# Attention with heads of 16: the products of transposed probabilities with V in one block per sequence, with four buffers for transposed probabilities

### What does this kernel compute?

```python
# L1_attn: banded self-attention            # L1_xattn: keys and values from the context
q, k, v = split(x @ Wqkv)                   # q from x @ Wq + bq; k, v from ctx @ Wk + bk, ctx @ Wv + bv
attn = softmax(mask(einsum('bhqd,bhkd->bhqk', q, k) * 16 ** -0.5))     # mask: |i - j| <= 8, first one only
out = einsum('bhqk,bhkd->bhqd', attn, v)    # heads of 16
x = layernorm(x + concat_heads(out) @ Wo + bo)
```

### Which lines change?

In TensorE's list, the products with V of the four quads of a sequence B, which stood one quad per step (steps 4B+3 to 4B+6), now stand together in step 4B+6. In that step the order is scores, output projection, fill, the sixteen products, then the transposes of quad 4B+4; in the other steps the order is scores, transposes, "zb", fill. The output projection moves ahead of the transposes. The transposed probabilities get four buffers in place of two, in another place of SBUF. On ScalarE the copy of the finished sums ("ze") stands one step later; VectorE's list is the same as before.

```diff
-    N.PT = m.place("nPT", [P, 2, QH, S], F32)
+    N.PT = Region(nc, r1.start + 44 * KB, 8 * KB).place("nPT", [P, 4, QH, S], F32)
+    m.at += 4 * KB
...
         for n in range(N_STEPS):
-            order += n_quad("s", n) + n_seq("zt", n, 9) + n_quad("t", n, 2) + n_quad("pv", n, 3)
-            order += n_seq("zb", n, 7) + n_seq("o", n, 10) + n_fill_of(n) + n_following(n)
+            order += n_quad("s", n) + n_seq("zt", n, 9) + n_seq("o", n, 10)
+            if (n - 6) % 4 == 0:
+                order += n_fill_of(n) + [("pv", 4 * B + q) for _, B in n_seq("pv", n, 6) for q in range(4)] + n_quad("t", n, 2)
+            else:
+                order += n_quad("t", n, 2) + n_seq("zb", n, 7) + n_fill_of(n)
+            order += n_following(n)
         return order
...
-            order += n_seq("ze", n, 5) + n_seq("zt", n, 8) + n_fill_of(n) + (later if n < NQUADS - 1 else [])
+            order += n_seq("ze", n, 6) + n_seq("zt", n, 8) + n_fill_of(n) + (later if n < NQUADS - 1 else [])
...
-                                        N.PT[:, n % 2, i, :], start=True, stop=True)
+                                        N.PT[:, n % 4, i, :], start=True, stop=True)
...
-            nc.scalar.activation(N.PT[:, n % 2, :, :].rearrange("p a b -> p (a b)"), ps[:, TB[n % 2], :],
+            nc.scalar.activation(N.PT[:, n % 4, :, :].rearrange("p a b -> p (a b)"), ps[:, TB[n % 2], :],
...
-                    nc.vector.tensor_copy(N.PT[:, i % 2, :, :].rearrange("p a b -> p (a b)"), ps[:, TB[i % 2], :]).then_inc(s["pt_even"], 1)
+                    nc.vector.tensor_copy(N.PT[:, i % 4, :, :].rearrange("p a b -> p (a b)"), ps[:, TB[i % 2], :]).then_inc(s["pt_even"], 1)
```

### Where does the old version spend its time?

How to read it: one execution, slowest core, us unless ns; L and a number is a source line. 1 busy time by engine, 2 the same in 40 slices (tenths; PEclk the granted TensorE clock), 3 DMA queues, 4 the chain that set the end, 5 groups by cost and what they waited for, 6 DMA issues and landing times.

```text
span 1543.5 us, 28590 instructions
## 1 busy us (share of the span) xinstructions
PE 1508.3 (98%) x11018; PEld 1311.6 (85%) x11018; DVE 994.8 (64%) x2129; ACT 728.1 (47%) x1878; POOL 204.7 (13%) x217
## 2 busy tenths in 40 slices
PE   7999999899999999999899999999999999999997
PEld 7998998789999999988788877777777889999997
DVE  6777777864554545577666567788887464444546
ACT  4665666622222222223233367788885444444443
POOL 1322232310000000000200033212221300000001
PEclk9999999999999999999999999999999999999999
DMA  6000100011000101000000367679760000000001
GB/s 220 1 15 1 42 2 1 29 40 42 26 29 27 53 27 39 26 10 35 1 14 1 52 100 119 80 103 114 125 99 28 4 25 28 28 27 27 27 0 54
DMA packets 43480, 66.50 MB, mean 43 GB/s; under 512 B 4592, under 2 KB 34032, under 8 KB 43248
## 3 DMA queue, kind: packets, MB, share of 16 engines
q1 hardware_dynamic: 42944, 64.70, 20.2%
q10 hardware_dynamic: 432, 0.39, 0.2%
HBM read 36.24 MB, written 2.10 MB: 25 GB/s over the span
## 4 chain that ended last, share of the span: by engine, by line
PE 90%; DVE 7%; ACT 1%; issue 1%; DMA 1%; POOL 0%; DVEq 0%; ACTq 0%; POOLq 0%; SPq 0%
PE ps L85 24%; PE ps L86 23%; PE ps L87 22%; PE ps L1909 3%; PE ps L1923 3%; PE ps L397 2%; PE ps L1954 2%; PE ps L1899 2%; PE ps L422 2%; PE ps L409 2%; PE ps L1937 1%; PE ps L1896 1%; DVE X L1520 1%; PE ps L1945 0%; DMA nQs<-nQc_h 0%
## 5 line engine op out<-in xcount | busy, mean ns | idle before, releaser
L876 ACT ACTIVATE m2hT_h<-ps 128x512 fp32r<-128x512 f32 x128 | 76.7, 599 | 281.3 <-PE ps L87 281.2
L1011 DVE TENSOR_TENSOR m6hT_l<-m6h,m6hT_h 128x512 fp32r<-128x512 f32 x128 | 88.5, 691 | 165.0 <-ACT m6hT_h L874 165.0
L1013 DVE SCALAR_TENSOR_TENSOR m2hT_l<-ps,m2hT_h 128x512 fp32r<-128x512 f32 x128 | 88.4, 691 | 163.4 <-ACT m2hT_h L876 163.4
L873 ACT ACTIVATE m6h<-ps,m6b 128x512 f32<-128x512 f32 x128 | 88.2, 689 | 197.1 <-PE ps L87 193.2
L2039 ACT ACTIVATE nPr<-ps,negm 128x128 f32<-128x128 f32 x512 | 147.2, 384 | 22.0 <-DVE negm L2142 21.4
L87 PE MATMUL ps<-w_h,m6hT_l 128*128 128x256 f32 x512 | 144.4, 282 | 0.0
L85 PE MATMUL ps<-w_h,m6hT_h 128*128 128x256 f32 x512 | 143.4, 280 | 0.6 <-DVE m6hT_l L1011 0.6
L86 PE MATMUL ps<-w_l,m6hT_h 128*128 128x256 f32 x512 | 143.6, 281 | 0.0
L87 PE MATMUL ps<-m2w_h,m2hT_l 128*128 128x256 f32 x448 | 126.8, 283 | 0.0
L86 PE MATMUL ps<-m2w_l,m2hT_h 128*128 128x256 f32 x448 | 126.7, 283 | 0.0
L85 PE MATMUL ps<-m2w_h,m2hT_h 128*128 128x256 f32 x448 | 126.3, 282 | 0.0
(11 more groups left out here) (325 smaller groups left out, 4337.0 us busy)
## 6 DMA issues: line engine op xcount, KB each, us to landing
nKm<-nKc_h SPq DMA_DIRECT2D x64, 128.0 KB, 4.2
nQs<-nQc_h SPq DMA_DIRECT2D x62, 128.0 KB, 5.4
raw<-in_w_e1i SPq DMA_DIRECT2D x9, 512.0 KB, 3.2
raw<-in_w_e1o SPq DMA_DIRECT2D x9, 512.0 KB, 3.2
raw<-in_w_e6i SPq DMA_DIRECT2D x9, 512.0 KB, 3.2
raw<-in_w_e6o SPq DMA_DIRECT2D x9, 512.0 KB, 3.2
nKm<-nKc_l SPq DMA_DIRECT2D x32, 128.0 KB, 4.8
nQs<-nQc_l SPq DMA_DIRECT2D x31, 128.0 KB, 5.5
```

Source lines behind the costliest of these rows:

```text
L873: nc.scalar.activation(c.h32[:, u % 2, :], ps[:, u % 2, :], ACT.Gelu, bias=bias)
L876: nc.scalar.activation(c.hT[0][:, ch, :], ps[:, u % 2, :], ACT.Relu).then_inc(c.s["hi_ready"], 1)
L1011: last = nc.vector.tensor_tensor(c.hT[1][:, ch, :], c.h32[:, u % 2, :], c.hT[0][:, ch, :].bitcast(F32), ALU.subtract)
L1013: last = nc.vector.scalar_tensor_tensor(c.hT[1][:, ch, :], ps[:, u % 2, :], 0.0, c.hT[0][:, ch, :].bitcast(F32), ALU.max, ALU.subtract)
```

### How long did it take before?

| what | before |
|---|---|
| median of 3 runs | 1546.05 us |
| the profiled execution: span | 1543.5 us |
| PE busy | 1508.3 us (98%) |
| DVE busy | 994.8 us (64%) |
| ACT busy | 728.1 us (47%) |
| share of TensorE in the chain that ended last | 90% |
| share of L1923, the product with V, in that chain | 3% |
| granted TensorE clock in all 40 slices | 9 tenths or more |

### Faster or slower?

The kernel now needs 1.4% more time.

The changed kernel takes 1567.05 us (median of 4 runs, 1566.54 to 1569.12) against 1545.38 us for the kernel before in the same comparison: a ratio of 1.0142, 95% interval 1.0128 to 1.0155, so 1.4% or 21.7 us slower.

A forecast was written before the change was run, and what follows sets the result against it. TensorE was taken to bound both attentions. The block's 27 us won, less 19 us lost to late transposes, made it some 8 us faster, about 1538 us, range 1524 to 1554.

The forecast's parts named there:

- What bounds the run: Both attentions: TensorE bounds, busy 49.6 of 50 us; VectorE and ScalarE have little to spare in the second attention.
- The block saves 0.85 us of TensorE per sequence: Products with V in one block: 1.15 us in place of 2.0 us; 27 us over 32 sequences, bounds 16 and 35.
- VectorE's unchanged list waits for the late transposes: Each fourth step: VectorE waits for transposes, copies them (0.68 us), then reaches the next maximum; exponentials and later scores come late.
- The loss is 0.6 us per sequence: Short steps behind the block run at the pace of VectorE and ScalarE, losing 0.6 us per sequence, 19 us.
- The strongest way to slower: VectorE's wait plus fill evacuations: at 1.1 us per sequence, 35 us lost against 27 won, near 1554 us; slower 0.28.
- The banded attention gains most: Banded attention, where VectorE has 22% idle, should gain most; no size given for that gain.
- the loss falls mainly on the cross-attention: The loss of 0.6 us per sequence, 19 us, was placed mainly in the second attention.

### Why was the prediction wrong?

The forecast was 8 us faster, 1538 us; the kernel came out 21.7 us slower, 1567.05 us. The main cause of the outcome: in every fourth step TensorE does the block of sixteen products before the transposes of the next sequence's first quad. VectorE stands idle until these transposes come, and has its copy, its statistics, the evacuation of a fill and the next maximum all to do afterwards. TensorE's next steps are now without products and come to PSUM banks that VectorE has not yet emptied: between 900 and 1160 us TensorE's matmuls wait 29.7 us for VectorE, where they waited 0.6 us before. With the transposes put in front of the block, and everything else of the order kept, that wait is 8.4 us and the kernel took 1536.33 us, 30.9 us less than the same kernel with the transposes behind it (1567.22 us, with the same five buffers).

- **What bounds the run: TensorE, with little to spare on VectorE and ScalarE in the cross-attention.** Right. With the transposes right behind the scores the block brought 0.78 us per sequence in the first 12 sequences, where VectorE had room, and 0.23 us in the next 16.
- **The block saves 0.85 us of TensorE per sequence, 27 us in all.** Right: 1.17 us in place of 2.0 us, so 0.83 us.
- **VectorE's unchanged list waits for the late transposes, so the next maximum and exponentials are late, and with them the scores two steps on.** The wait was right: the copies wait 59.5 us between 900 and 1160 us, where they waited for nothing before. The way from there to TensorE was wrong in the main: TensorE's matmuls wait 1.4 us for exponentials, and 28.2 us for evacuations of fills that stand behind the copy in VectorE's list.
- **The loss is 0.6 us per sequence, 19 us.** This is the step that failed. The figure was set without a sum from rows. The two medians differ by +21.7 us, and with 27 us won that is a loss of some 48 us or 1.5 us per sequence. It has two parts. Late transposes cost 34.4 us: with them right behind the scores the kernel took 1532.65 us. The other 14 or so are TensorE time that was won and that the run could not use even then: 0.60 us per sequence in 16 sequences mostly of the cross-attention, some 10 us, and the rest in the end of the run, which became 2.8 us longer in place of shorter.
- **The strongest way to slower: VectorE's wait, with the fills that it evacuates behind it, at 1.1 us per sequence, 1554 us.** The path was named rightly, as the 28.2 us show, and its price was too small; the range ended there.
- **The banded attention gains most.** Wrong in sign: its first 12 sequences took 115.1 us in place of 112.9. That the loss falls mainly on the cross-attention was right: 18.1 us in the next 16.

Rivals fell as follows. Moving only VectorE's copy one step down its list gave 1551.64 us: the order of that list explains 15.4 us, not the whole, since the idle time then stands before the next scores (47.0 us). The late transposes without the block gave 1562.38 us: they cost 17.6 us by themselves, and the block in front of them turns its own saving into a further loss of 4.7 us. The output projection ahead of the transposes costs nothing (1532.37 us), the fill 4.0 us, and a fifth buffer alone changes nothing (1567.22 us). The later copy of the sums on ScalarE and the new place of the buffers are also in the kernel of 1532.65 us, so they are not the loss by themselves. Which engine keeps the cross-attention from the rest of the 27 us stays open: with the transposes right behind the scores TensorE's weight loads wait about as long for ScalarE's exponentials as for VectorE there (3.6 and 3.5 us between 1040 and 1130 us, 0.5 and 0.2 us before).

### What carries over to other kernels?

When work is gathered into one long block on the bounding engine, ask what the other in-order engines can do during the block, and issue in front of it whatever feeds them: the same block came with -12 us or +22 us by the place of four transposes. Follow the other engine's list behind its wait to whatever the bounding engine itself waits for; here that was the emptying of PSUM banks more than the next scores. Time taken out of the bounding engine's short steps can also take away the cover of the other engines' work there: with late transposes the block, which saves 27 us of TensorE, made the kernel 4.7 us slower. To place work ahead of such a block may take one more buffer; here that buffer alone brought nothing.

### What did the hardware show?

Sixteen products on four column groups cost 1.00 us from their first load to the next operation's, four of them 0.34 us (0.13 and 0.21 us): a further four add 0.22 us. Within the block the loads follow one another without a stop (0.79 us busy), and only after the last are there 0.21 us of idle.

The waits also cost some of TensorE's clock. Busy time by stretch of the changed kernel:

```profile
core 0: us, PE busy (x) PEld busy (x) DVE busy (x) ACT busy (x) POOL busy (x), PEclk, DMA share, GB/s
...
1130.00:1132.00 2.00, 0.50 (x5) 0.35 (x4) 1.85 (x5) 0.76 (x2) 0.77 (x2) 1.00 0.00 0
...
1134.00:1136.00 2.00, 2.00 (x7) 1.61 (x6) 1.26 (x3) 0.89 (x4) 0.91 (x1) 0.50 1.17 140
...
1138.00:1140.00 2.00, 2.00 (x39) 1.58 (x37) 1.08 (x2) 2.00 (x9) 0.00 (x0) 1.00 0.32 42
```

After a stretch in which TensorE was busy for only 0.50 of 2 us, the granted clock fell to 0.50, the lower of its two levels (1.2 GHz), and was full again by 1138; it fell again near 1154 us, after two stretches with 1.12 and 1.27 us of work in 2. The matmuls of one fill then start 0.43 us apart in place of 0.23. (The Trainium skill names the same two rates in "Part 1: The HAM clock gate" of its page "TensorE: Matmul & The Clock Gate"; 0.50 and 1.00 here agree.) With the clock at 0.83 over 10 us in two places the work lost is at most 2 x 1.7 us, a small part of the 21.7 us. The launches of this kernel fit: 1569.12 us with a mean granted clock of 0.991, this one, and 1566.54 us with 0.994.
